# Fused attention and expert layers on eight cores: one attention step after each selection round, and routing marks transposed within the third dense expert

## The edit

The twelve steps of stage F2a weighed 0.83 each; they now weigh 1.0 for the first eight, then 0.6, 0.35, 0.05 and 0.05, where a round of the second thread's X2 weighs 1.0. In stage F1 TensorE transposes the marks before the last of the four token tiles of the third dense expert's result, and counts the slots before the first tile of the fourth's; before, it transposed ahead of the fourth's result and counted in its middle.

```diff
-WEIGHT = {..., "F1": 3, "F2a": 0.83, "F2b": 3, "X3": 3, "F3": 1.7}
+WEIGHT = {..., "F1": 3, "F2b": 3, "X3": 3, "F3": 1.7}
...
     if st == "F0a":
         return [5.0 if s == 0 else 3.0] + [3.0] * (steps_of(st) - 1)
+    if st == "F2a":
+        return [1.0] * H8 + [0.6, 0.35, 0.05, 0.05]
...
                             for k in range(TILES):
+                                if e == DENSE - 2 and k == TILES - 1:
+                                    turn_marks(st, s)
                                 if e == DENSE - 1 and k == 0:
                                     yield
-                                    turn_marks(st, s)
-                                if e == DENSE - 1 and k == TILES // 2:
                                     count_slots(st, s)
```

More of the change, by code:

```diff
@@ L133, in other_values @@
     return {(0, 0): ((0, 0, "y"),), (1, 0): ((1, 0, "y"), (0, 1, "t")), (0, 1): ((1, 1, "y"),)}.get((s, k), ())
-WEIGHT = {"X0": 3.3, "F0a": 2, "F0": 5, "N1": 2, "X1": 2.8, "G1": 2, "F1": 3, "F2a": 0.83, "F2b": 3, "X3": 3, "F3": 1.7}
+WEIGHT = {"X0": 3.3, "F0a": 2, "F0": 5, "N1": 2, "X1": 2.8, "G1": 2, "F1": 3, "F2b": 3, "X3": 3, "F3": 1.7}
 LIGHT = 3.2
```

## The program it belongs to

```python
# L1_ffn: every expert takes the k tokens that score highest (k = 32 of each 128)
probs = softmax(einsum('ntd,ed->nte', x, gate_w))          # 8 experts
g, m = top_k(probs.transpose(0, 2, 1), k)
xin = x[batch_idx, m]
h = gelu(einsum('nekd,edf->nekf', xin, w1)); h = einsum('nekf,efd->nekd', h, w2)
out = zeros.at[batch_idx, m].add(g[..., None] * h)
...
# L2_xattn: 16 heads, each keeps its 32 largest of 77 scores
topk_scores, topk_indices = top_k(scores, 32)
context = einsum('bhsk,bhskd->bhsd', softmax(topk_scores), sel_V)
...
# L2_ffn: attention of 8 heads within 256 tokens, head outputs weighted by 3 kept gates
attn = softmax(einsum('bhid,bhjd->bhij', q * scale, k))
proj = einsum('bhtd,hde->bhte', einsum('bhij,bhjd->bhid', attn, v), Wo) + bo
out = einsum('bhte,bth->bte', proj, scores)
```

## Where the time went without the edit

| | before |
|---|---|
| time, median of 3 runs (lowest to highest) | 443.33 us (441.92 to 444.1) |
| profiled execution, its own time | 441.46 us |
| span of its slowest core | 439.7 us |
| busy: TensorE (PE), VectorE (DVE) | 355.9 us (81%), 315.1 us (72%) |
| busy: ScalarE (ACT), GpSimd (POOL) | 199.8 us (45%), 169.2 us (38%) |
| chain that ended last, by engine | PE 57%, DVE 23%, ACT 7%, POOL 5%, DMA 5% |

### Profiler output for the unedited kernel

The page is one execution under the profiler, slowest core; times in us unless marked ns, Lnnn a source line. Parts: engine busy times, 40 slices in busy tenths (PEclk is TensorE's granted clock), DMA queues, the critical chain, the costliest instruction groups (busy, mean ns, idle before and its releaser), DMA issues.

```text
span 439.7 us, 6235 instructions; the slowest of 8 cores (430.1 to 439.7 us)
## 1 busy us (share of the span) xinstructions
PE 355.9 (81%) x1883; PEld 273.4 (62%) x1883; DVE 315.1 (72%) x1255; ACT 199.8 (45%) x467; POOL 169.2 (38%) x185
## 2 busy tenths in 40 slices
PE   5779999999999967886999975487354988798585
PEld 2569867677777734773668973385233767567455
DVE  5794665688677756934992938996999869646652
ACT  2455696576667602523332542325222587257032
POOL 4145314656665622420401300776557834000121
PEclk9999999898988888996889995655856999999988
DMA  8900017764455420000081100011000000000000
GB/s 203 305 6 0 26 47 194 176 133 138 98 143 126 119 72 1 0 1 1 0 288 50 48 1 1 1 28 31 1 0 1 4 0 2 0 1 0 2 1 12
DMA packets 14521, 24.86 MB, mean 57 GB/s; under 512 B 1278, under 2 KB 5782, under 8 KB 14231
## 3 DMA queue, kind: packets, MB, share of 16 engines
q1 hardware_dynamic: 14467, 24.46, 20.4%
q10 hardware_dynamic: 20, 0.01, 0.0%
HBM read 23.35 MB, written 1.11 MB: 56 GB/s over the span
## 4 chain that ended last, share of the span: by engine, by line
PE 57%; DVE 23%; ACT 7%; POOL 5%; DMA 5%; issue 3%; SPq 1%; DVEq 0%
PE scores L847 8%; PE turned L866 7%; PE result L720 5%; DVE selection L1678 5%; PE scores L897 4%; PE scores L673 4%; PE result L940 3%; PE turned L861 3%; PE turned L693 3%; DVE m8b L1671 3%; PE scores L1044 2%; DVE probabilities L1694 2%; DVE mx L1692 2%; DMA values_by_rows<-values_X_X 2%; DMA expert_ring<-in_experts 2%
## 5 line engine op out<-in xcount | busy, mean ns | idle before, releaser
L2222 POOL TENSOR_TENSOR w_low<-expert_ring,w_high 128x512 fp32r<-128x512 f32 (+1 forms) x32 | 38.8, 1231 | 52.7 <-ACT w_high L1251 48.2
L1367 ACT ACTIVATE big<-scores,small_weights 128x512 f32<-128x512 f32 x64 | 42.0, 683 | 27.1 <-PE scores L847 26.2
L2147 POOL TENSOR_TENSOR rstd<-ve,minus_half 128x2 f32<-128x2 f32 (+1 forms) x16 | 10.9, 680 | 94.0 <-DVE ve L1602 93.2
L673 PE MATMUL scores<-keys_X_X,queries 128*128 128x308 f32 x64 | 25.8, 539 | 19.4 <-ACT probabilities L1301 18.1
L1678 DVE MATCH_REPLACE8 selection<-m8b,selection 128x77 f32<-128x77 f32 x192 | 40.8, 249 | 0.0
L2207 POOL TENSOR_TENSOR probabilities<-probabilities,rs 128x616 f32<-128x616 f32 (+1 forms) x20 | 22.1, 1114 | 38.5 <-DVE rs L1707 38.5
L693 PE MATMUL turned<-ident,probabilities 128*128 128x128 f32 (+2 forms) x130 | 22.5, 298 | 17.7 <-POOL probabilities L2189 7.0
L1288 ACT ACTIVATE big<-turned 128x384 f32<-128x384 f32 (+2 forms) x40 | 20.2, 513 | 34.3 <-PE turned L693 34.3
L720 PE MATMUL result<-values_X_X,big 128*128 128x128 f32 x260 | 35.3, 286 | 0.7 <-ACT big L1288 0.7
L720 PEld LDWEIGHTS result<-values_X_X,big 128*128 128x128 f32 x260 | 33.4, 201 | 2.2 <-ACT big L1288 1.5
L847 PE MATMUL scores<-x_high,w_high 128*128 128x512 f32 x64 | 33.3, 521 | 1.5 <-POOL w_low L2222 1.5
(11 more groups left out here) (275 smaller groups left out, 937.0 us busy)
## 6 DMA issues: line engine op xcount, KB each, us to landing
expert_ring<-in_experts SPq DMA_DIRECT2D x48, 256.0 KB, 4.4
productsF<-gates_by_row SPq DMA_DIRECT2D x16, 256.0 KB, 5.0
head_weights<-in_heads SPq DMA_DIRECT2D x1, 2048.0 KB, 13.6
head_weights<-in_heads3F SPq DMA_DIRECT2D x1, 2048.0 KB, 10.7
small_weights<-in_small SPq DMA_DIRECT2D x1, 832.0 KB, 8.3
values_by_rows<-values_X_X SPq DMA_DIRECT2D x1, 616.0 KB
values_X_X<-values_by_rows SPq DMA_DIRECT2D x1, 576.0 KB
values_by_rows<-values_X_X SPq DMA_DIRECT2D x1, 308.0 KB
```

The source lines that it names most:

```text
L673: ins = nc.tensor.matmul(bank(s, b)[:, 0:4 * KEYS], query[:, s, k * P:(k + 1) * P], K[st][:, c:c + 4 * KEYS], start=True, stop=True)
L1367: nc.scalar.activation(big[:, s, (slot_ + f) * SEQ:(slot_ + f + 1) * SEQ], sc[:, s, f % 2, :], ACT.Gelu, bias=bias1(e, f)).then_inc(*a.tic ...
L2222: nc.gpsimd.tensor_tensor(low[:, n % 2, cols], raw(n, part)[:, cols], exact(high[:, n % 2, cols]), ALU.subtract)\
```

## Timing with the edit

Change in run time: -0.47%.

The changed kernel takes 441.6 us against 444.11 us for the kernel before (medians of 20 runs each); the ratio is 0.9953, 95% interval 0.9937 to 0.997. By the ratio that is about 2 us, where 5.3 were forecast, and the time lies at the upper edge of the range. The profiled execution took 442.89 us, the span of its slowest core 441.1 us.

A forecast was written before the change was run, and what follows sets the result against it. The prediction took VectorE to set the end where the new weights act. From 443.33 us it took 5.4 for stalls and 0.4 for the marks, added 0.5 for new waits: 438.0 us, range 435.0 to 441.6.

The forecast's parts named there:

- The stalls: VectorE in the second half's selection: one round more for each head's scores ends its stalls, 5.4 us off the path.
- new short waits may give back some 0.5 us: VectorE's new waits for scores, above all the third and fourth heads' behind packed TensorE, may give back some 0.5 us.
- The end of the selection: VectorE was read as packed after 363 (13.71 of 14 us) through to the selection's end, which next stages wait for.
- The marks: Transposes of the marks move about 2 us forward on TensorE, with no wait at the new place; worth 0.4 us.
- The warning: Heads starting later push the attention's tail on TensorE behind the selection's end: 2.85 us more, 446.2 us; slower given 0.06.

## Looking back

### Why the prediction was wrong in size and right in direction

The forecast was 438.0 us against 443.33, and the changed kernel measured 441.6 against 444.11, ratio 0.9953 (0.9937 to 0.997). The main cause of the small gain: the new order shortens the selection by 2.5 us (56.3 to 53.8, medians of eight cores) and not by 4.9, and behind it TensorE's clock falls on six of eight cores, which costs 1.6 to 3.3 us there that the kernel before did not pay.

- **The stalls: right in mechanism, but only two of four went.** The forecast was that VectorE stood still 5.4 us because a maximum of the first half's keyed attention, one per head, was queued ahead of a selection round of the second half that could run, and that a round more for each head's scores would end all four stalls. With one maximum after each round the stalls of 1.49 and 3.12 us, at the first and the sixth head, are gone. At the third and the fourth head, where 0.60 and 0.18 us were lost, it is now 0.88 and 0.18.
- **The term "new short waits may give back some 0.5 us" was mis-sized: it measured 2.2 us.** Three heads still wait for scores, 0.88, 0.18 and 1.12 us on core 5. The third head's scores wait for ScalarE, which finishes the first head's exponentials at 349.7 us behind the copies that packed TensorE feeds it. The eighth head's wait behind the eight exponentials of the last selection unit, queued ahead of the sixth head's; its maximum stands directly behind the seventh's, at the one place where the forecast itself had two steps follow one round. I took the queues of TensorE and ScalarE as able to follow VectorE; they had been hidden by its stalls.
- **The end of the selection stood in the sum at nothing: it cost 1.06 us.** The forecast read VectorE as packed through to the end of the selection from a window that stops 5.4 us ahead of the residual. The last probabilities were ready earlier, but TensorE was then still at the keyed attention's tail and at four filler matmuls (nobody reads them) placed for a longer wait: from the start of VectorE's last probabilities to the residual it took 6.74 us instead of 5.68. TensorE's timeline at that place, the kernel before (core 0) and then the changed one (core 5):

```profile
377.14 1.03 PE L561 MATMUL turned<-onesb 128*128 128x512 bf16 x4
378.51 0.55 PE L693 MATMUL turned<-ident,probabilities 128*128 128x128 f32 x3 [0.34 <-DVE probabilities L1727]
380.35 0.52 PE L693 MATMUL turned<-ident,probabilities 128*128 128x128 f32 x3 [1.29 <-DVE probabilities L1727]
```

```profile
374.76 1.03 PE L563 MATMUL turned<-onesb 128*128 128x512 bf16 x4
375.63 0.49 PE L695 MATMUL turned<-ident,probabilities 128*128 128x128 f32 x3
376.70 0.55 PE L695 MATMUL turned<-ident,probabilities 128*128 128x128 f32 x3 [0.58 <-ACT big L1290]
```

  Before, each transpose waits for VectorE; after, neither does, and the fillers run straight into the first. With the four fillers taken out the 6.74 us became 6.07. So 5.4 - 2.2 - 1.06 leaves 2.1 us on the two cores shown, and the selection measured 2.5 less on the median core; core by core VectorE waited 5.4 to 6.6 us for these maxima before and 2.1 to 3.1 after, so a closer fit is not to be had from two cores.
- **The clock behind the selection was missing from the sum.** From the copy of the next norm's transposed rows to the last maximum it took 14.06 us on every core before, and 15.7 to 17.33 us on six of eight cores after. The granted clock in the first 3.5 us was 0.53 on core 5, mostly the lower level of 1.2 GHz, against 1.00. With the weights alone the same showed on five of six cores, with the marks alone on none. With five matmuls that nobody reads in the 1.21 us for which TensorE idles ahead of the norm's transposes, it was 14.06 us on all eight cores again, at an unchanged selection of 53.9 us; the same filler in the kernel before left the 14.06 us as they were and gained nothing (ratio 1.0069, 1.0007 to 1.0131). The changed kernel ran at 0.9906 of the kernel before with this filler (0.9821 to 0.999) and at 0.9952 without it when run again (0.9888 to 1.0015), so the times alone do not show the filler's gain; the stage lengths do.
- **This agrees with the Trainium skill**, page "TensorE: Matmul & The Clock Gate", Part 1 (The HAM clock gate), where "the default state is throttled, and activity releases the throttle": added matmuls alone kept the clock at 1.00 here.
- **What stays open** is why the clock falls after and not before. In both kernels TensorE runs the same filler behind the last products, idles 1.2 us for the norm and 0.47 us for the copied rows, and on two of the eight cores (one of eight when the changed kernel was run again) it does not fall after the change either. That the weights bring it and matmuls in the idle time take it away is shown; the rule behind it is not.
- **The clock falls further on as well, in every kernel and at places that differ by core.** From the last maximum to the end it took 39.4 to 41.2 us before, 39.4 to 42.9 after, and 38.5 to 39.5 with the filler behind the selection. Core 5, the last to end in the profiled execution of the changed kernel, is granted 0.84 there and takes 42.9 us, core 0 of the kernel before 0.91 and 39.4. So of what the filler took off between the residual and the end (3.4 us by medians, 3.2 by means of the cores) only 1.6 us, by means, lies ahead of the last maximum.
- **The marks were right, a little small.** The forecast said 0.4 us and no wait at the new place; from the end of the dense result to the layer's residual it went from 16.90 to 16.29 us on every core, 0.61 us, and it was 16.29 again with the marks moved alone. The marks had been taken at 231.1 us, 3 us before TensorE came to them.
- **The warning came true in part.** The forecast's case for a slower kernel was that the attention's tail would end behind the selection. It does end last now, but it cost 1.06 us and not a round of 2.85 us.

Added up from the stages, -0.6 at the marks, -2.5 in the selection and +1.7 from the residual to the end (58.5 to 60.2) make -1.4 us on the median core of one execution; the medians of the runs differ by 2.5 us, and 20 runs of the changed kernel scatter by more than this difference.

### What to carry to other kernels

A stall in one engine's queue is worth its length only up to the next engine that ends last: after taking it out on paper, replay the queues that feed it and those that follow it with their own static order, above all at the stage's end, where fillers sized for the old wait may lie on the path. Look at the granted clock in the stage behind as well: here the new order in one stage was followed by the lower level in the next (3.59 us for eight matmuls that had taken 1.99), and matmuls that nobody reads, in the idle time ahead of it, took that away.

### What the runs showed of the hardware

An idle time of 1.21 us, with 0.47 us more a little later, was followed by the lower clock on 13 of 16 cores in two executions of the changed kernel, although TensorE had been granted 1.00 for over 40 us before it; the same two gaps in the kernel before were followed by it on none of eight. Some 1.24 us of bf16 matmuls in the longer gap kept the clock at 1.00 on eight of eight, and the transposes that wait there came no later: 2.90 us behind the residual with them (core 7) and 2.89 without (core 5).
